# Another distribution of the side work over the slots of a two-layer attention kernel

## The chip, the cores and the metric

The kernel runs on one core of a Trainium2 chip. The metric is the device time of one execution in microseconds (us), of which three were taken. The engines have their own instruction streams, each worked off in the order in which it was written, and meet through semaphores: TensorE (PE, matmuls and transposes; PEld is its weight load), VectorE (DVE), ScalarE (ACT), GpSimd (POOL) and SyncE (SP, which issues the DMAs).

## The reference

Sixteen batches of 256 tokens with 256 features pass through two layers. Each layer adds a cross-attention and then a feed-forward part to `x`, both scaled by the tanh of a gate:

```python
x = x + jnp.tanh(g_xattn[0]) * _L0_xattn_ref(_layernorm(x), ctx_1024, ctx_1024, ...)   # CoPE attention
x = x + jnp.tanh(g_ffn[0])   * _L0_ffn_ref(_layernorm(x), ...)                        # 8 experts, top 2, one shared
x = x + jnp.tanh(g_xattn[1]) * _L1_xattn_ref(_layernorm(x), ctx_1024, ...)            # "cross"
x = x + jnp.tanh(g_ffn[1])   * _L1_ffn_ref(_layernorm(x), ...)                        # "gated"
```

The first attention has positions that depend on its content (CoPE), for each of 16 heads:

```python
gates = sigmoid(attn_logits)
pos = flip(cumsum(flip(gates, -1), -1), -1)
pos = minimum(pos, npos_max - 1)
logits_int = einsum('bhqd,dn->bhqn', query, pos_emb)
cope = take_along_axis(logits_int, ceil(pos)) * w + take_along_axis(logits_int, floor(pos)) * (1 - w)
scores = softmax(logits + cope)          # logits = Q K^T / sqrt(16)
```

The expert part, with `swiglu(h) = g * sigmoid(1.702 g) * (l + 1)` of the clipped even and odd entries, runs all nine experts on all tokens:

```python
h1 = einsum('td,efd->etf', xt, w1) + b1;  h3 = einsum('td,efd->etf', xt, w3) + b3
y = einsum('etf,edf->etd', swiglu(h1 * h3), w2) + b2
out = einsum('te,etd->td', cw, y) + shared expert        # cw is zero but for the two best experts
```

"Cross" is a plain 16-head attention. "Gated" is a self-attention with normalized queries, whose output is scaled per token by a sum of softmax gates.

## The kernel before, in words

Weights are transposed and laid out once, in the first 170 us. Then one block runs everything. Its unit is the slot: 277 of them, `SLOTS = G + H + LAG + 1`, with G = 256 heads (16 batches of 16) and LAG = 4.

**Core.** Slot s does the CoPE attention of head s, pipelined: scores of head s + 2 and the table product of head s + 1 on PE (`raw`, `table`), the gates of head s + 1 on ACT, masks, rises and six conditional moves of head s on DVE (L716, L695, L725), the position scan of head s + 1 (L687), then the scan and the sum of head s - 1 (L741, L747); POOL does four element-wise operations in the slot, from the masks on (L630, L634, L640, L644). Two hand-overs close the cycle: DVE's last move lets ACT copy the slope (L603); DVE's position scan lets ACT write `shift` (L556, `whole_part`), and the next slot's masks on DVE wait for that `shift`.

**Side.** Everything else of batch b (the output of the CoPE attention, experts, cross, gated) is written as four generators, one for each of PE, ACT, DVE and POOL, cut by `yield` into 110 pieces of the same numbering. Piece n of DVE uses what piece n of PE and ACT made. Pieces 0 to 3 close the CoPE attention and norm x; 4 to 21 are the experts, two pieces each (a gate piece: half an expert up and the clip L965; a linear piece: the other half, the tanh L895, L970, L972, L975 and the sum L981); 22 and 23 end them; then come, for cross and for gated, some pieces of projections, 16 pieces S (scores on PE, a row maximum of two heads on DVE at each second one, L1265), one for the maxima, 16 pieces V (scores again on PE, an exp on ACT, L1198; nothing on DVE; after each fourth one PE weighs the values, L364), one for the last of these, and three or four that turn heads to tokens (L1286), project and add to x. The side of batch b starts in slot 16 b + 20 and is spread over 16 slots and a bit of the next.

**Where in a slot.** `PLAN` gives for each of these slots two strings. The first has a letter for each piece on PE and ACT: F (first: on ACT behind the exps of the core and ahead of the copy `core_pT`, L595), M (middle: between that copy and slope and `shift`), L (last: behind `shift`, at the slot's end). The second has a digit for each piece on DVE: 0 to 4 is behind that move, 5 behind the position scan and ahead of the scan L741, 6 at the slot's end. The two strings of a slot need not hold the same pieces: DVE may be a piece behind. POOL does its pieces behind its core work.

**Ahead.** A third set of generators prepares the keys, queries and values of the next batch for the core, 16 pieces a batch, placed by `AHEAD` at the end of slots. Piece 3 and piece 4 hold a projection on PE, its copy on ACT and its second part on DVE (L319).

Of the kernel before, what the change touches and what calls it, by code (L numbers as in the profile page):

```python
# [30 lines left out]
B = 16  # L31
H = 16
# [6 lines left out]
NE = E + 1  # L39
F = 256  # L40
# [8 lines left out]
MOVES = (32, 16, 8, 4, 2, 1)  # L49
# [51 lines left out]

LAG = 4
MAXIMA = (5 * "F" + 12 * "M" + 4 * "L", "0" + 4 * "2" + 4 * "3" + 4 * "4" + 8 * "5")
VALUES = (6 * "F" + 5 * "L", 11 * "5")
PLAN = [("FMM", "136"), ("FFML", "245"), ("FFL", "135"), ("FFL", "135"), ("FFL", "135"), ("FFML", "1245"),
        ("FFL", "1245"), ("FFML", "1346"), MAXIMA, VALUES, ("FFFMLL", "000556"),
        ("FMM", "346"), ("FMM", "046"), MAXIMA, VALUES, ("FFFMLL", "000556"), ("F", "1")]
AHEAD = [1, 1, 1, 1, 1, 1, 0, 0, 2, 1, 1, 1, 2, 1, 1, 1]  # L110
G = B * H
SLOTS = G + H + LAG + 1


def side_plan(s):

    b, q = divmod(s - H - LAG, H)
    rest = PLAN[H] if q == 0 and 1 <= b <= B else ("", "")
    new = PLAN[q] if 0 <= b < B else ("", "")
    return rest[0] + new[0], rest[1] + new[1]  # L120


def side_pieces(s):

    groups = side_plan(s)[0]
    return groups.count("F"), groups.count("M"), groups.count("L")


def ahead_pieces(s):

    return AHEAD[s % H] if s >= 8 else 0

# [301 lines left out]
def core_tensor(nc, k, pe, side, ahead):  # L434
# [27 lines left out]
    table(0)  # L462
    raw(1)
    for s in range(SLOTS):
        first, middle, final = side_pieces(s)
        if 6 <= s < G + 3 and s % 4 == 2:
            values((s - 6) // 4)
        for _ in range(first):
            next(side)
        g = s - 2  # L470
        if 0 <= g < G:
            pe.wait_ge(sem["core_exp"], NT * (g + 1))
            if g >= 1:
                pe.wait_ge(sem["core_pT_ready"], g)
            if g >= 4 and g % 4 == 0:
                pe.wait_ge(sem["core_o_ready"], g // 4)
            transpose_tokens(nc, k, k.bank[3], k.core_prob).then_inc(sem["core_pT_psum"], 1)
        if s + 2 < G:
            raw(s + 2)
        for _ in range(middle):  # L480
            next(side)
        if s + 1 < G:
            table(s + 1)
        for _ in range(ahead_pieces(s)):
            next(ahead, None)
        for _ in range(final):
            next(side)


def ahead_scalar(nc, k, act, b):  # L490
# [36 lines left out]
def core_scalar(nc, k, act, side, ahead):  # L527
# [32 lines left out]
    keep_scores(0)  # L560
    whole_part(0)
    for s in range(SLOTS):
        first, middle, final = side_pieces(s)
        if s < G:
            act.wait_ge(sem["core_shift"], s + 1)
            if s >= 1:
# [6 lines left out]
        if 0 <= g < G:  # L573
            b, h = divmod(g, H)
# [7 lines left out]
        if 6 <= s < G + 3 and s % 4 == 2:  # L582
            n = (s - 6) // 4
# [13 lines left out]
        for _ in range(middle):  # L597
            next(side)
        if s < G:
            act.wait_ge(sem["core_moved"], s + 1)  # L600
# [18 lines left out]
def core_pool(nc, k, pool, side, ahead):  # L619
    sem = k.sem  # L620
    for s in range(SLOTS):
        g = s - 1
# [54 lines left out]
def core_vector(nc, k, dve, step, side, ahead):  # L677
# [1130 lines left out]
```

## Time and profile before

| | us |
|---|---|
| median of 3 runs | 5137.21 (5127.12 to 5143.57) |
| the profiled execution | 5137.21 |
| its span in the profile | 5135.5 |
| DVE busy | 3981.5 (78% of the span) |
| PE busy | 3439.1 (67%) |
| ACT busy | 2429.6 (47%) |
| POOL busy | 1385.9 (27%) |

The profiled execution is the one whose time is the median. Its span is 1.7 us shorter than its time. A slot starts, for what follows, where DVE starts the first masks (L716) of its head; times "at +6.9" are us from there.

### The profile page before, as it was taken

To read this page: it belongs to the slowest core of one execution; us is meant where nothing else is said; L and a number is where in the kernel's file an instruction comes from. 1 tells how busy PE (TensorE), PEld (TensorE's weight loads), DVE (VectorE), ACT (ScalarE), POOL (GpSimd) and SP (SyncE) were. 2 spreads that over 40 slices of the span, in tenths; PEclk is the share of its full clock that TensorE was granted. 3 is DMA by queue.
4 is the path that set the end of the run, shared out by engine and by line. 5 is a ranking of instruction groups with operands and counts; after the bars stand their busy time and mean duration, and the time that the engine had idled before them with its cause. 6 is when DMAs were issued, how large, how long until landed. Compare 5 with 4: busy or idle time off the path is not lost.

```text
span 5135.5 us, 64542 instructions
## 1 busy us (share of the span) xinstructions
PE 3439.1 (67%) x21126; PEld 2246.7 (44%) x21126; DVE 3981.5 (78%) x8619; ACT 2429.6 (47%) x5505; POOL 1385.9 (27%) x1125
## 2 busy tenths in 40 slices
PE   3347676766767667676766767667675766767676
PEld 2125354453535435354443535435363443635363
DVE  3699787787978778787887978778797887978753
ACT  2454544545444444444545445444544545455432
POOL 0342322323232232222223222232322223232200
PEclk7558686686867768687686957768586776867686
DMA  4000000000000000000000000000000000000000
GB/s 124 13 5 1 1 11 1 11 1 3 9 1 11 1 11 1 1 11 1 11 1 8 4 1 11 1 11 1 1 11 1 11 1 11 1 1 7 1 7 3
DMA packets 42691, 40.93 MB, mean 8 GB/s; under 512 B 6468, under 2 KB 42342, under 8 KB 42360
## 3 DMA queue, kind: packets, MB, share of 16 engines
q1 hardware_dynamic: 42360, 36.85, 2.3%
q8 instruction: 167, 2.74, 0.2%
q14 instruction: 164, 1.34, 0.1%
HBM read 32.64 MB, written 4.19 MB: 7 GB/s over the span
## 4 chain that ended last, share of the span: by engine, by line
DVE 44%; PE 24%; ACT 14%; issue 13%; POOL 2%; DVEq 0%; POOLq 0%; ACTq 0%; DMA 0%; SPq 0%
DVE banks L725 8%; DVE row_negmax L1265 5%; DVE u L954 4%; PE banks L364 4%; DVE masks L716 4%; PE banks L286 4%; PE banks L273 3%; DVE eg_eth L972 3%; DVE c L687 3%; PE banks L295 2%; DVE o L981 2%; PE banks L328 2%; DVE steps L741 2%; PE banks L802 2%; ACT core_prob L579 2%
## 5 line engine op out<-in xcount | busy, mean ns | idle before, releaser
L725 DVE COPY_PREDICATED banks<-masks,banks 128x448 f32<-128x448 int16 (+5 forms) x1536 | 1030.8, 671 | 35.9
L630 POOL TENSOR_TENSOR steps<-slope,rises 128x512 f32<-128x512 f32 x256 | 301.0, 1176 | 2722.5 <-DVE masks L716 2562.2
L802 PE MATMUL banks<-xn,w 128*128 128x256 f16 x6912 | 872.2, 289 | 88.2 <-ACT h L874 58.3
L802 PEld LDWEIGHTS banks<-xn,w 128*128 128x128 f16 x6912 | 703.0, 104 | 254.9 <-ACT h L874 67.4
L716 DVE TENSOR_SCALAR masks<-shift 128x512 int16<-128x512 int16 x1536 | 334.7, 289 | 156.5 <-ACT shift L556 152.3
L687 DVE TENSOR_TENSOR_SCAN c<-gate,cap 128x514 f32<-128x514 f32 x256 | 371.7, 1452 | 88.2 <-POOL neg_rest L640 87.1
L1265 DVE TENSOR_REDUCE row_negmax<-banks 128x4 f32<-128x1024 f32 x256 | 299.9, 1217 | 141.4 <-PE banks L349 141.4
L815 PE MATMUL banks<-w,a 128*128 128x256 f32 x1152 | 299.7, 407 | 80.2 <-DVE o L981 80.2
L644 POOL TENSOR_TENSOR partial<-partial,core_scores 128x512 f32<-128x512 f32 x256 | 350.4, 1369 | 0.1
L640 POOL TENSOR_TENSOR neg_rest<-shift,c 128x512 f32<-128x512 bf16 x256 | 295.9, 1156 | 183.1 <-ACT shift L568 105.7
L874 ACT ACTIVATE h<-banks,b 128x256 f32<-128x256 f32 x576 | 239.6, 467 | 198.4 <-PE banks L802 197.8
L634 POOL TENSOR_TENSOR partial<-slope,neg_rest 128x512 f32<-128x512 f32 x256 | 324.5, 1267 | 0.0
L451 PE MATMUL banks<-table,core_queries 64*128 64x256 f16 x512 | 122.2, 328 | 283.8 <-ACT slope L603 283.7
L741 DVE TENSOR_TENSOR_SCAN steps<-keep,steps 128x512 f32<-128x512 bf16 x256 | 309.1, 1207 | 0.5
L364 PE MATMUL banks<-a,v 128*32 128x256 f32 x768 | 163.2, 570 | 200.3 <-ACT xT L1198 200.3
L603 ACT ACTIVATE slope<-banks 128x512 f32<-128x512 f32 x256 | 152.4, 595 | 304.7 <-DVE banks L725 304.7
L273 PE MATMUL banks<-ident,core_prob 128*128 128x128 f32 x1024 | 224.1, 359 | 107.4 <-ACT core_prob L579 95.9
L895 ACT ACTIVATE eg_eth<-eg_eth 128x512 f32<-128x512 f32 x144 | 90.6, 630 | 423.7 <-DVE eg_eth L965 423.4
L1115 PE MATMUL banks<-eg_eth,h 64*128 64x256 f16 x1024 | 275.6, 383 | 21.8 <-ACT small L1185 17.5
L595 ACT ACTIVATE core_pT<-banks 128x512 f32<-128x512 f32 x256 | 152.9, 597 | 278.9 <-PE banks L273 278.2
L1116 PE MATMUL banks<-small,pick 64*128 64x256 bf16 x1024 | 278.7, 389 | 0.0
L815 PEld LDWEIGHTS banks<-w,a 128*128 128x128 f32 x1152 | 223.7, 203 | 120.5 <-DVE a L975 86.0
(262 smaller groups left out, 7686.5 us busy)
## 6 DMA issues: line engine op xcount, KB each, us to landing
stage<-in_L_ffn_w SPq DMA_DIRECT2D x16, 512.0 KB, 5.5
ahead<-in_ctx SPq DMA_DIRECT2D x32, 128.0 KB, 2.2
ahead<-in_x SPq DMA_DIRECT2D x32, 128.0 KB, 2.3
u<-in_ctx SPq DMA_DIRECT2D x32, 128.0 KB
x<-in_x SPq DMA_DIRECT2D x32, 128.0 KB
out<-x SPq DMA_DIRECT2D x32, 128.0 KB, 1.8
stage<-in_L_ffn_w SPq DMA_DIRECT2D x8, 256.0 KB, 6.1
stage<-in_L_ffn_sw SPq DMA_DIRECT2D x2, 512.0 KB, 4.2
```

The source lines that it names most:

```text
L273: last = nc.tensor.transpose(bank[:, c * S + t * P:c * S + (t + 1) * P], src[:, t, c * P:(c + 1) * P], k.ident[:])
L364: last = nc.tensor.matmul(bank[rows, group * S:(group + 1) * S], v[:, c, h * width:h * width + 32], pT[h % len(pT)][:, c, :], start=(c == ...
L630: nc.gpsimd.tensor_tensor(k.steps[:, g % 2], k.slope[:], k.rises[:, g % 2], ALU.mult)\
L634: nc.gpsimd.tensor_tensor(k.partial[:], k.slope[:], k.neg_rest[:], ALU.mult).then_inc(sem["core_steps"], 1)
L644: nc.gpsimd.tensor_tensor(k.partial[:], k.partial[:], k.core_scores[:, g % 3], ALU.add)\
L687: nc.vector.tensor_tensor_scan(k.c[:].rearrange(flat)[:, ::-1], k.gate[:].rearrange(flat)[:, ::-1], k.cap[:].rearrange(flat)[:, ::-1], 0.0 ...
L716: last = nc.vector.tensor_scalar(k.masks[:, n], k.shift[:, :, 0:S], b, None, ALU.bitwise_and)
L725: move = nc.vector.copy_predicated(tab[:, :, 0:S - b], k.masks[:, n, :, 0:S - b], tab[:, :, b:S])
L741: summed = step(nc.vector.tensor_tensor_scan(z.rearrange(flat)[:, ::-1], k.keep[:].rearrange(flat)[:, ::-1], z.rearrange(flat)[:, ::-1], 0 ...
L802: last = nc.tensor.matmul(k.bank[bank][:, f * S:(f + 1) * S], w[:, e, a, c, par, f * P:(f + 1) * P], k.x_parts[:, b, c, :], start=(n == 0) ...
L815: last = nc.tensor.matmul(k.bank[7][:, t * D:(t + 1) * D], k.a[:, e % 2, f, t * P:(t + 1) * P], k.w2[:, e, f, :], start=(f == 0), stop=(f ...
L1265: nc.vector.tensor_reduce(k.row_negmax[:, :, h - 1:h + 1].rearrange("p t h -> p h t"), both, axis=AX.X, op=ALU.max, negate=True).then_inc( ...
```

## The change

`PLAN` and its strings go, and with them the third place (L) on PE and ACT and the last place (6) on DVE. In their place stands a list of 110 weights, `PIECE_TIMES`; the pieces are cut into 16 runs of about equal weight, one for each slot, and all four engines get the same pieces in the same slot. Of the n pieces of a slot, PE and ACT do the first (2n + 1) // 3 at F and the rest at M; DVE spreads the n evenly over the six places 0 to 5. LAG goes from 4 to 3, and the last slot, which was there for the piece that the plan left over, goes: 275 slots. `AHEAD` starts in slot 5 instead of 8 of each batch. No instruction of the computation is added or removed.

```diff
+PHASES = [0.5] * (H + 1) + [1.4] * (H + 1)
+PIECE_TIMES = [4] * (4 + 2 * NE) + [2] * 2 + [6] * 4 + PHASES + [5] * 3 + [3.5] * 7 + PHASES + [4] * 4
...
-LAG = 4
-MAXIMA = (5 * "F" + 12 * "M" + 4 * "L", "0" + 4 * "2" + 4 * "3" + 4 * "4" + 8 * "5")
-VALUES = (6 * "F" + 5 * "L", 11 * "5")
-PLAN = [("FMM", "136"), ("FFML", "245"), ("FFL", "135"), ("FFL", "135"), ("FFL", "135"), ("FFML", "1245"),
...
+LAG = 3
+PIECES = [0] * H
+for at in range(len(PIECE_TIMES)):
+    PIECES[int((sum(PIECE_TIMES[:at]) + PIECE_TIMES[at] / 2) * H / sum(PIECE_TIMES))] += 1
+FIRST = [(2 * n + 1) // 3 for n in PIECES]
+AHEAD = [1, 1, 0, 1, 1, 2] + [1] * (H - 6)
 G = B * H
-SLOTS = G + H + LAG + 1
+SLOTS = G + H + LAG
...
 def side_pieces(s):
-    groups = side_plan(s)[0]
-    return groups.count("F"), groups.count("M"), groups.count("L")
+    return (PIECES[(s - LAG) % H], FIRST[(s - LAG) % H]) if s >= H + LAG else (0, 0)
 def ahead_pieces(s):
-    return AHEAD[s % H] if s >= 8 else 0
+    return AHEAD[s % H] if s >= 5 and s < G + 5 else 0
...
@@ core_scalar and core_tensor: the middle and the last place
-        for _ in range(middle):
+        for _ in range(pieces - first):
             next(side)
...
-        for _ in range(final):
-            next(side)
...
@@ core_vector
-        for _ in range(places.count(str(n))):
+        for _ in range((n + 1) * pieces // len(MOVES) - n * pieces // len(MOVES)):
             next(side)
```

The pieces of the 16 side slots, numbered 0 to 15 from the one in which a batch's side starts:

| slot | before, PE and ACT | now, pieces | now, of them at F | what they are now |
|---|---|---|---|---|
| 0 | 3 | 4 | 3 | end of CoPE, norm |
| 1 to 5 | 4, 3, 3, 3, 4 | 3, 4, 4, 3, 4 | 2, 3, 3, 2, 3 | all 18 expert pieces |
| 6 | 3 | 4 | 3 | end of experts, cross norm, projections |
| 7 | 4 | 6 | 4 | cross stacks, 4 S |
| 8 | 21 | 19 | 13 | 12 S, maxima at F; V0 to V5 at M |
| 9 | 11 | 10 | 7 | V6 to V12 at F; V13 to V15 at M |
| 10 | 6 | 4 | 3 | heads to tokens, x |
| 11 | 3 | 4 | 3 | gated norm, projections |
| 12 | 3 | 11 | 7 | gated stacks, 8 S |
| 13 | 21 | 16 | 11 | 8 S, maxima, V0, V1 at F; V2 to V6 at M |
| 14 | 11 | 10 | 7 | V7 to V13 at F; V14, V15 and the last weighing at M |
| 15 | 6, and 1 in the next | 4 | 3 | heads to tokens, gates, x |

The first place is ACT's order in a slot of V pieces of the cross attention. `core_pT`, `slope` and `shift` belong to the core, `core_queries` to the ahead work; `a`, `xn`, `xT`, `ctxT` and `o` are the six buffers that the exps of V pieces write, and `u` is the copy of weighed values. Before:

```order
L595 ACTIVATE core_pT<-banks 128x512
L603 ACTIVATE slope<-banks 128x512
L556 ACTIVATE shift<-c,floor 128x2x256
L335 ACTIVATE core_queries<-banks 128x2x256
L1198 ACTIVATE xT<-banks 128x512
L1198 ACTIVATE ctxT<-banks 128x512
L1191 ACTIVATE u<-banks 128x256
L1198 ACTIVATE o<-banks 128x512
L1198 ACTIVATE a<-banks 128x512 x2
L568 ACTIVATE shift<-shift 128x512
```

Now (slot 9; lines have other numbers in the changed kernel: L585 is the old L595, L593 slope, L546 `shift`, L1185 the exp of a V piece):

```order
L585 ACTIVATE core_pT<-banks 128x512
L1185 ACTIVATE a<-banks 128x512
L1185 ACTIVATE xn<-banks 128x512
L1178 ACTIVATE u<-banks 128x256
L1185 ACTIVATE xT<-banks 128x512
L593 ACTIVATE slope<-banks 128x512
L546 ACTIVATE shift<-c,floor 128x2x256
L327 ACTIVATE core_keys<-banks 128x2x256
L558 ACTIVATE shift<-shift 128x512
```

The exps of V pieces that stood behind `shift` now stand ahead of it.

The second place is DVE's order in the slot that turns the heads of the cross attention to tokens (`rsum`, `o`). Before:

```order
L725 COPY_PREDICATED banks<-masks,banks 128x2x254
L725 COPY_PREDICATED banks<-masks,banks 128x2x255
L687 SCALAR_TENSOR_TENSOR c<-gate,cap 128x514
L1286 RECIPROCAL rsum<-banks 128x16
L1287 TENSOR_TENSOR o<-banks,rsum 128x256
L1286 RECIPROCAL rsum<-banks 128x16
L1287 TENSOR_TENSOR o<-banks,rsum 128x256
L741 SCALAR_TENSOR_TENSOR steps<-keep,steps 128x512
```

Now (L713 is the move, L675 the position scan, L1273 and L1274 the old L1286 and L1287):

```order
L713 COPY_PREDICATED banks<-masks,banks 128x2x248
L1273 RECIPROCAL rsum<-banks 128x16
L1274 TENSOR_TENSOR o<-banks,rsum 128x256
L1273 RECIPROCAL rsum<-banks 128x16
L1274 TENSOR_TENSOR o<-banks,rsum 128x256
L713 COPY_PREDICATED banks<-masks,banks 128x2x252
L713 COPY_PREDICATED banks<-masks,banks 128x2x254
L713 COPY_PREDICATED banks<-masks,banks 128x2x255
L675 SCALAR_TENSOR_TENSOR c<-gate,cap 128x514
```

The piece moved from behind the position scan to behind the third move, and PE's and ACT's part of it is no longer behind V pieces in the same slot.

## Rows read from the trace of the kernel before

**Rows 1.** The page: busy times, and the chain by engine.

```profile
PE 3439.1 (67%) x21126; PEld 2246.7 (44%) x21126; DVE 3981.5 (78%) x8619; ACT 2429.6 (47%) x5505; POOL 1385.9 (27%) x1125
DVE 44%; PE 24%; ACT 14%; issue 13%; POOL 2%; DVEq 0%; POOLq 0%; ACTq 0%; DMA 0%; SPq 0%
```

**Rows 2.** Windows: stretch and its length, busy by engine, granted clock, DMA.

```profile
340.60:350.20 9.60, 4.79 (x28) 1.97 (x28) 9.24 (x20) 5.84 (x14) 4.73 (x4) 0.50 0.00 0
2600.81:2620.79 19.98, 13.16 (x91) 10.05 (x90) 19.46 (x40) 5.79 (x12) 5.29 (x4) 0.92 0.00 1
2663.83:2687.35 23.52, 13.30 (x86) 6.73 (x85) 18.31 (x33) 9.71 (x22) 4.84 (x4) 0.53 0.00 1
2777.57:2790.24 12.67, 8.73 (x87) 3.95 (x85) 9.26 (x20) 10.07 (x23) 4.75 (x4) 0.85 0.01 2
```

**Rows 3.** Waits of DVE: line, releaser, total us, times, longest.

```profile
DVE rsum L1286 <- PE banks L373: 208.1, 32, 20.3
DVE masks L716 <- ACT shift L556: 152.3, 32, 5.9
DVE row_negmax L1265 <- PE banks L349: 141.4, 32, 6.3
DVE ahead L319 <- ACT ahead L311: 118.0, 32, 6.3
DVE c L687 <- POOL neg_rest L640: 87.1, 29, 3.4
DVE u L1226 <- PE banks L295: 25.2, 16, 5.7
```

**Rows 4.** Timeline of ACT: start, duration, line, output and input.

```profile
2782.19 0.19 ACT L579 ACTIVATION_READ_ACCUMULATOR core_prob<-steps,negmax 128x1 f32 x1
2788.44 0.60 ACT L595 ACTIVATE core_pT<-banks 128x512 f32<-128x512 f32 x1 [1.25 <-PE banks L273]
2789.41 0.73 ACT L556 ACTIVATE shift<-c,floor 128x512 int16<-128x512 f32 x1
2791.10 0.59 ACT L1198 ACTIVATE xT<-banks 128x512 f32<-128x512 f32 x1
2795.93 0.60 ACT L1198 ACTIVATE a<-banks 128x512 f32<-128x512 f32 x1 [2.50 <-PE banks L1116]
2796.43 0.62 ACT L568 ACTIVATE shift<-shift 128x512 bf16<-128x512 int16 x1
```

**Rows 5.** Timeline of DVE in the same slot and the next.

```profile
2787.06 0.08 DVE L747 DVE_READ_ACCUMULATOR2_ANT negmax<- 128x1 f32 x1
2790.24 1.31 DVE L716 TENSOR_SCALAR masks<-shift 128x512 int16<-128x512 int16 x6 [3.09 <-ACT shift L556]
2798.39 2.22 DVE L687 TENSOR_TENSOR_SCAN c<-gate,cap 128x514 f32<-128x514 f32 x1 [2.38 <-POOL neg_rest L640]
2805.62 0.26 DVE L1286 RECIPROCAL rsum<-banks 128x16 f32<-128x16 f32 x1 [5.01 <-PE banks L373]
```

**Rows 6.** Timeline of expert slots from 2600.81 on, all engines.

```profile
2600.40 0.19 ACT L579 ACTIVATION_READ_ACCUMULATOR core_prob<-steps,negmax 128x1 f32 x1
2604.89 1.64 DVE L972 SCALAR_TENSOR_TENSOR eg_eth<-eg_eth 128x512 f32<-128x512 f32 x1
2609.14 1.97 PE L815 MATMUL banks<-w,a 128*128 128x256 f32 x8 [3.12 <-DVE o L981]
2612.39 2.79 PE L802 MATMUL banks<-xn,w 128*128 128x256 f16 x24 [0.53 <-ACT h L874]
2613.42 0.68 DVE L972 SCALAR_TENSOR_TENSOR eg_eth<-eg_eth 128x512 f32<-128x512 f32 x1
2624.49 0.81 DVE L970 TENSOR_SCALAR xT<-u 128x512 f32<-128x512 f32 x1
```

**Rows 7.** DVE's x of each batch: one row for all 16, and batch 14's.

```profile
L1335 DVE TENSOR_TENSOR x<-x,bo_gated x16: 691/692/693, 678.5 to 5131.0; 128x512 f32<-128x512 f32 x16
4927.52 0.69 DVE L1335 TENSOR_TENSOR x<-x,bo_gated 128x512 f32<-128x512 f32 x1
```

More of the change, by code:

```diff
@@ L100 @@
 }
-LAG = 4
-MAXIMA = (5 * "F" + 12 * "M" + 4 * "L", "0" + 4 * "2" + 4 * "3" + 4 * "4" + 8 * "5")
-VALUES = (6 * "F" + 5 * "L", 11 * "5")
-PLAN = [("FMM", "136"), ("FFML", "245"), ("FFL", "135"), ("FFL", "135"), ("FFL", "135"), ("FFML", "1245"),
-        ("FFL", "1245"), ("FFML", "1346"), MAXIMA, VALUES, ("FFFMLL", "000556"),
-        ("FMM", "346"), ("FMM", "046"), MAXIMA, VALUES, ("FFFMLL", "000556"), ("F", "1")]
-AHEAD = [1, 1, 1, 1, 1, 1, 0, 0, 2, 1, 1, 1, 2, 1, 1, 1]
-G = B * H
-SLOTS = G + H + LAG + 1
[L115 to L120, printed above, removed]
+LAG = 3
[4 more added lines that the diff above has]
+AHEAD = [1, 1, 0, 1, 1, 2] + [1] * (H - 6)
+G = B * H
+SLOTS = G + H + LAG
 def side_pieces(s):
-    groups = side_plan(s)[0]
-    return groups.count("F"), groups.count("M"), groups.count("L")
+    return (PIECES[(s - LAG) % H], FIRST[(s - LAG) % H]) if s >= H + LAG else (0, 0)
 def ahead_pieces(s):
-    return AHEAD[s % H] if s >= 8 else 0
+    return AHEAD[s % H] if s >= 5 and s < G + 5 else 0
 def raised_by(b):
@@ L464, in core_tensor @@
     for s in range(SLOTS):
-        first, middle, final = side_pieces(s)
+        pieces, first = side_pieces(s)
         if 6 <= s < G + 3 and s % 4 == 2:
@@ L562, in core_scalar @@
     for s in range(SLOTS):
-        first, middle, final = side_pieces(s)
+        pieces, first = side_pieces(s)
         if s < G:
@@ L596, in core_scalar @@
                 .then_inc(sem["core_pT_ready"], 1)
-        for _ in range(middle):
+        for _ in range(pieces - first):
             next(side)
@@ L607, in core_scalar @@
             next(ahead, None)
-        for _ in range(final):
-            next(side)
 def ahead_pool(nc, k, pool, b):
@@ L648, in core_pool @@
             pool.wait_ge(sem["core_rest"], s + 1)
-        for _ in side_plan(s)[1]:
+        for _ in range(side_pieces(s)[0]):
             next(side)
@@ L696, in rises, with some_pieces @@
             .then_inc(sem["core_rises"], 1)
-    def some_pieces(places, n):
-        for _ in range(places.count(str(n))):
+    def some_pieces(pieces, n):
+        for _ in range((n + 1) * pieces // len(MOVES) - n * pieces // len(MOVES)):
             next(side)
@@ L709, in core_vector @@
     for s in range(SLOTS):
-        places = side_plan(s)[1]
-        if H + LAG <= s < SLOTS - 1 and s % H == LAG:
+        pieces, _ = side_pieces(s)
+        if s >= H + LAG and s % H == LAG:
             head_sums(s // H - 1)
@@ L727, in core_vector @@
                     moved = step(move, wait=False)
-                    some_pieces(places, n)
+                    some_pieces(pieces, n)
                 else:
@@ L732, in core_vector @@
             for n in range(len(MOVES) - 1):
-                some_pieces(places, n)
+                some_pieces(pieces, n)
         if s + 1 < G:
             scan(s + 1)
-        some_pieces(places, len(MOVES) - 1)
+        some_pieces(pieces, len(MOVES) - 1)
         g = s - 1
@@ L751, in core_vector @@
             dve.wait_ge(sem["core_z_ready"], NT * (g + 1))
-        some_pieces(places, len(MOVES))
         for _ in range(ahead_pieces(s)):
```

## The prediction

> **What bounds the kernel now.** Read first the page's busy times and its chain. DVE is busy 78% of the span and holds 44% of the chain; PE has 67% and 24%, ACT 47% and 14% [rows 1]. No engine is full, so neither busy time alone nor one wait sets the time. Then cut the span: DVE ends batch 0 at 678.5, batch 14 at 4927.5 and batch 15 at 5131.0 [rows 7]. Between the first two lie 14 batches at (4927.5 - 678.5) / 14 = 303.5 us; the last 203.5 us are batch 15's side work without a core. The middle is what to explain: 16 slots, 19.0 us each. A slot with no side work is 9.6 us, of which DVE is busy 9.2 [rows 2]: the core alone already fills DVE. With side work a slot is DVE's core part, plus DVE's side part, plus what DVE waits. The expert slot from 2600.81 is 19.98 us with DVE busy 19.46; the slot of maxima from 2663.83 is 23.52 with 18.31; the slot of V pieces from 2777.57 is 12.67 with 9.26 [rows 2]. So expert slots are DVE-bound, the attention slots wait.
>
> The list of DVE's waits says for whom. In the 15 batches that run beside the core: masks for ACT's `shift` 152.3 / 15 = 10.2 us a batch; `rsum` for PE's heads 5.0 at each of two places, 10.0 (its total of 208.1 has the last batch's waits in it, up to 20.3 each); row maxima for PE 141.4 / 16 = 8.8; the second part of the ahead keys and queries 118.0 / 15 = 7.9; the position scan for POOL 87.1 / 15 = 5.8; the gated queries 25.2 / 16 = 1.6 [rows 3, 5]. That is 44 us of 303.5. The change removes no work, so its effect is what it does to these waits, to what DVE's operations last beside POOL, and to the number of slots.
>
> **The slots.** One slot less stands ahead of the first side work (LAG 3 for 4), and it is a bare one: -9.6 us [rows 2]. The slot dropped at the end held one piece with nothing beside it, which now stands a slot earlier in the same chain: 0. The 203.5 us at the end keep their order on each engine, without a core to interleave: 0, with bounds of -5 and +5.
>
> **V pieces ahead of `shift`, a loss.** Before, in a slot of V pieces ACT did six at F, then `core_pT`, slope and `shift`, and five more behind it at L. DVE has nothing of its own in V pieces and is done at +9.6 (2787.06 plus 0.1, less the slot's start at 2777.57 [rows 2]). `core_pT` started at +10.9, the next masks 1.8 later, 3.1 of it waited [rows 4, 5]. Five V pieces took from 2791.10 to 2796.43, 1.1 us each, more than the exp's own 0.6, since PE's scores and its weighings pace them [rows 4]. Now slot 9 has seven V at F, so `core_pT` comes at +10.9 + 1.1 = +12.0; three V at M are 3.3, and the 1.8 follow: masks at +17.1, DVE done at +9.6, a wait of 7.5. Slot 14 has in its M two V and the last weighing with its copy, for which I take 2.2 + 2.3: masks at +18.3, wait 8.7. Both find ACT late, for its ahead copy now stands behind a `shift` that DVE was waiting for; 0.7 each. In slot 8 DVE has six row maxima (1.14 each) and 0.9 of small ones on top and is done at +17.3; the maxima reach ACT at +14; then transposes 1 and six V, 6.6, and slope and `shift`, 1.3: masks at +22.9, wait 5.6. Slot 13 in the same way: DVE done at +15.1, maxima at ACT at +11, two V, transposes, five V (7.7 + 1), 1.3: +21.0, wait 5.9. Slot 6, where the cross projections are at M, waits 2.5. Sum 7.5 + 8.7 + 1.4 + 5.6 + 5.9 + 2.5 = 31.6, against 10.2 before: **+21**. Bounds: at the exp's own pace of 0.6 the 17 pieces at M cost 8.5 less, +13; at the half clock that the maxima slot had (0.53 [rows 2]) a fifth more, +26.
>
> **What the lag of DVE behind the L pieces cost, a gain.** V pieces at L ran into the next slot: ACT's copy of `shift` (L568) came at 2796.43, 6.2 after the masks, so POOL's `neg_rest` was late and the scan waited 2.38; and the heads followed three more pieces at F, so `rsum` waited 5.01 [rows 4, 5]. Now nothing stands behind `shift` but one ahead piece: the scan's 5.8 go. In slot 10 only the last weighing precedes the heads: ACT's copy at about +5.5, eight transposes 1.5 to 2, DVE there at +3.6 (masks 1.5, three moves 2.1): it waits 3 for the cross, and nothing for the gated, whose last weighing lies a slot earlier: 3 for 10.0. Together **-13**; bounds -9 and -15.
>
> **Ahead, a gain.** The keys' projection starts when the last move has released slope and table. Before, DVE had a short piece and its two scans to do meanwhile. Now slots 4 and 5 have a linear expert piece (3.5 us) at place 5 behind the move. Of 7.9 I leave 1.5: **-6**; bounds -2 and -7.9.
>
> **Gated norm and row maxima.** The norm needs POOL's power, and POOL is at its four core operations until about +6.9 (its 5 us of work [rows 2] start behind the masks). At place 1 instead of 3, DVE waits 2.6 for it instead of 0.9; then the query projection, with only one move to cover it, 3.6 for 1.6; the gated gates about 1 more for ACT; a piece at M before `shift` 1 more: **+6**. The stacks of keys and queries run in the same slot as the first maxima, so the wait for scores stays as it was, at two places of about 4.4: 0; bounds -3 and +4.
>
> **Experts.** 18 pieces sit in five slots, not in six and a bit. Slots here are bound by DVE and its work is the same, so the sum over slots is too: 0. ACT is ahead of DVE (its exps ended at 2600.59, before the masks at 2600.81 [rows 6]), so a linear piece at place 1, whose tanh now stands at F of the same slot, does not wait. PE needs for two experts a slot 4 x 2.79 + 2 x 1.97 = 15.1 [rows 6], with core and ahead about 18.5, under the 21 of DVE. T pieces in slot 0 wait some 2 more for the projection. **+2**; bounds 0 and +12 (PE at half clock, below).
>
> **POOL beside DVE.** The same operation of a linear piece took 1.64 at 2604.89, while POOL was at work, and 0.68 at 2613.42 [rows 6]. Two such operations make a linear piece at place 1 or 2 cost 1.9 more. Before, three of nine stood there; now four (experts 1, 3, 5, 7). A clip beside POOL took 0.81 at 2624.49 [rows 6]; if half of that is POOL, as with L972, the four gate clips that now stand at places 1 and 2 cost 0.4 each more, 1.6. Together 3.5, of which I take **+3**; bounds 0 and +6.
> On this the Trainium skill (page "SBUF — State Buffer", section "Who interferes with whom") says that a DVE instruction with two SBUF inputs, or a `tensor_scalar` in a two-port mode, takes a port pair as an exclusive lock against GpSimd, and that the one that issues first holds it for its whole instruction. By that rule each of the four clips could wait for a whole POOL operation, some 1.2, instead of 0.4, and the term would be +6 instead of +3. The trace agrees that a clip waits, by 0.4 in the row shown.
>
> **Sum.** A batch: 21 - 13 - 6 + 6 + 2 + 3 = +13. Times 15, less 9.6: +185. From the profiled execution's 5137.21 (1.7 over its span, and the median of the runs itself) that is 5322; I say **5320**, 3.6% slower.
>
> **Rivals.**
> 1. *Faster: the late pieces were the cost.* Place: ACT behind `shift`. If PE has the scores of V pieces ready, so that they run at ACT's 0.6, the first term is +13; if the ahead waits go whole and the others lie at their low ends (-15, -7.9, +3, 0, 0), the batch is -7, and the time 5137 - 105 - 10 = 5022. It turns faster as soon as the V term is below about +9 (21 - 13, and 0.6 a batch for the slot less) with the other terms as I have them. For it: 23 us a batch of waits are really removed. Against: 1.1 a piece was measured with PE's scores already three pieces ahead.
> 2. *PE becomes the bound of the expert slots.* At half clock the 15.1 become near 25, over DVE's 21: 4 us in five slots, +20 a batch: 5320 + 300 = 5620. For: the clock was half in the maxima slots. Against: it was 0.92 in the expert slot [rows 2].
> 3. *The waits only move.* DVE's work is fixed and each wait removed comes back elsewhere: 5137 - 10 = 5127. For: the engines are all below 80%. Against: V pieces at M hold up `shift` in four slots and DVE has no work there to cover it.
>
> **How the numbers follow.** My forecast with its bounds 0.67, rival 1 0.16, rival 2 0.07, rival 3 0.10. The forecast's own range adds the bounds in part: 0 to +22 a batch, 5130 to 5460. The whole range takes in rival 3 and the nearer half of the PE case: 5120 to 5480. A measurement tells about 0.3% (15 us) from no change. Faster: rival 1 and the lower side of rival 3, 0.18; same 0.07; slower 0.75.
>
> **What would show it.** Slots of V pieces (9 and 14) of 17 to 19 us where one was 12.7, masks waiting for `shift` near 30 us a batch, some 450 in all; the waits of the scan for `neg_rest` almost gone; `rsum` under 100 in all; the ahead second parts under 40; DVE's busy time up by about 30. If the masks' waits stay under 250, the V term is wrong; if PE's share in the expert slots is over 95% and DVE waits there for L802, rival 2 is right.

## The result, and the profile after

The changed kernel takes 5250.49 us (median of 4, 5247.47 to 5251.86); the kernel before, measured beside it, 5135.41. The ratio is 1.0224 (95% 1.021 to 1.0236): 115 us slower, where the forecast of 5320 meant 185 more. The page of the changed kernel, with busy times and the chain, answers [rows 1]:

```profile
span 5250.2 us, 64557 instructions
PE 3337.5 (64%) x21126; PEld 2217.6 (42%) x21126; DVE 3946.1 (75%) x8619; ACT 2428.4 (46%) x5505; POOL 1397.6 (27%) x1125
DVE 44%; PE 26%; issue 12%; ACT 12%; POOL 3%; DVEq 0%; POOLq 0%; ACTq 0%; DMA 0%; SPq 0%
```

DVE is busy 35 us less than before and the span is 115 longer: the loss is waiting alone. The list of DVE's waits (line, releaser, total us, times, longest) answers [rows 3]. Old L716 is L704, old L1265 L1252, old L1286 L1273, old L319 L311, old L1226 L1213:

```profile
DVE masks L704 <- ACT shift L546: 434.8, 90, 8.2
DVE row_negmax L1252 <- PE banks L341: 159.7, 32, 5.9
DVE x L1021 <- PE banks L287: 99.4, 32, 5.0
DVE rsum L1273 <- PE banks L365: 97.5, 25, 19.0
DVE xn L251 <- POOL side_rstd L257: 60.1, 48, 2.0
DVE u L1213 <- PE banks L287: 59.9, 16, 5.7
DVE ahead L311 <- ACT ahead L303: 15.4, 4, 6.6
DVE c L675 <- ACT gate L530: 1.0, 1, 1.0
```

The wait for `shift` rose by 282.5 (152.3 before). `rsum` fell by 110.6, the ahead parts by 102.6, and the position scan no longer waits for POOL (87.1 before). Two lines are new in size: `x` (27.3 before) and the gated queries `u` (25.2 before). The list is nearly what was forecast (some 450, under 100, under 40, gone). As the experiments show, it is not yet the cause.

The windows of the changed kernel in one steady batch (columns as in [rows 2]) are slots 0, 8, 9, 10, 11, 12 and 14:

```profile
2560.57:2579.41 18.84, 11.18 (x39) 8.31 (x40) 13.43 (x33) 6.46 (x16) 5.43 (x5) 0.61 0.14 43
2717.90:2739.46 21.56, 10.47 (x67) 4.48 (x68) 15.67 (x30) 7.38 (x17) 4.73 (x4) 0.50 0.00 1
2739.46:2755.89 16.43, 10.16 (x87) 5.28 (x86) 9.23 (x20) 11.59 (x26) 4.72 (x4) 0.71 0.00 0
2755.89:2772.99 17.10, 12.05 (x67) 7.12 (x65) 11.44 (x26) 7.64 (x18) 4.72 (x4) 0.61 0.00 1
2772.99:2795.16 22.17, 11.53 (x53) 8.31 (x54) 15.00 (x33) 8.55 (x20) 10.86 (x6) 0.73 0.00 0
2795.16:2818.55 23.39, 10.74 (x60) 5.01 (x58) 17.67 (x29) 10.82 (x23) 5.98 (x4) 0.50 0.00 1
2838.92:2856.28 17.36, 10.76 (x100) 5.17 (x98) 9.24 (x20) 11.32 (x25) 4.74 (x4) 0.74 0.00 1
```

Length less DVE's busy time is what a slot waits: 5.4, 5.9, 7.2, 5.7, 7.2, 5.7 and 8.1. Slots 9 and 14, of V pieces, are 16.4 and 17.4 long (17 to 19 forecast). Before, the one in [rows 2] was 12.7, but that was a short one: over the batches slots 9 and 14 had a mean of 14.5 and 14.9. ACT in slot 9, its timeline from `core_pT` on, and then DVE around the slot:

```profile
2752.25 0.60 ACT L585 ACTIVATE core_pT<-banks 128x512 f32<-128x512 f32 x1 [1.26 <-PE banks L265]
2752.80 0.60 ACT L1185 ACTIVATE a<-banks 128x512 f32<-128x512 f32 x1
2754.51 0.63 ACT L593 ACTIVATE slope<-banks 128x512 f32<-128x512 f32 x1
2754.99 0.76 ACT L546 ACTIVATE shift<-c,floor 128x512 int16<-128x512 f32 x1
...
2739.42 1.31 DVE L704 TENSOR_SCALAR masks<-shift 128x512 int16<-128x512 int16 x6 [5.64 <-ACT shift L546]
2745.10 1.83 DVE L675 TENSOR_TENSOR_SCAN c<-gate,cap 128x514 f32<-128x514 f32 x1
2748.88 0.08 DVE L735 DVE_READ_ACCUMULATOR2_ANT negmax<- 128x1 f32 x1
2755.85 1.31 DVE L704 TENSOR_SCALAR masks<-shift 128x512 int16<-128x512 int16 x6 [6.88 <-ACT shift L546]
```

DVE is done at 2748.96 and starts masks 6.9 later. `core_pT` came at +12.8 (12.0 forecast). The three V pieces behind it, with a copy of weighed values, took 1.7 in all and not 3.3: ACT waits for PE at none of them. The masks came at +16.4 instead of +17.1. In slot 8 the wait was 5.6, as forecast to the tenth.

### The profile page after: what moved, and what is told of

It reads as the page before. It is cut to its first block, busy times and chain, and to the rows that moved or that the text cites. A ratio compares the mean times of both kernels' runs of the same rounds, so it can differ in the third digit from the quotient of the medians.

```text
span 5250.2 us, 64557 instructions
## 1 busy us (share of the span) xinstructions
PE 3337.5 (64%) x21126; PEld 2217.6 (42%) x21126; DVE 3946.1 (75%) x8619; ACT 2428.4 (46%) x5505; POOL 1397.6 (27%) x1125
## 4 chain that ended last, share of the span: by engine, by line
DVE 44%; PE 26%; issue 12%; ACT 12%; POOL 3%; DVEq 0%; POOLq 0%; ACTq 0%; DMA 0%; SPq 0%
DVE banks L713 7%; DVE row_negmax L1252 5%; DVE masks L704 4%; PE banks L287 4%; DVE u L941 4%; DVE steps L729 4%; PE banks L356 4%; PE banks L265 3%; PE banks L789 3%; DVE c L675 3%; PE banks L320 3%; DVE eg_eth L959 2%; PE banks L278 2%; DVE o L968 2%; DVE steps L735 2%
## 5 line engine op out<-in xcount | busy, mean ns | idle before, releaser
L713 DVE COPY_PREDICATED banks<-masks,banks 128x448 f32<-128x448 int16 (+5 forms) x1536 | 1028.1, 669 | 28.3
L789 PE MATMUL banks<-xn,w 128*128 128x256 f16 x6912 | 852.5, 285 | 111.2 <-ACT h L861 111.2
L704 DVE TENSOR_SCALAR masks<-shift 128x512 int16<-128x512 int16 x1536 | 334.7, 288 | 438.5 <-ACT shift L546 434.8
L1252 DVE TENSOR_REDUCE row_negmax<-banks 128x4 f32<-128x1024 f32 x256 | 306.1, 1215 | 159.7 <-PE banks L341 159.7
L675 DVE TENSOR_TENSOR_SCAN c<-gate,cap 128x514 f32<-128x514 f32 x256 | 341.6, 1335 | 1.0 <-ACT gate L530 1.0
L729 DVE TENSOR_TENSOR_SCAN steps<-keep,steps 128x512 f32<-128x512 bf16 x256 | 310.6, 1213 | 2.1
L802 PE MATMUL banks<-w,a 128*128 128x256 f32 x1152 | 277.8, 384 | 50.0 <-DVE o L968 49.8
L341 PE MATMUL banks<-h,eg_eth 64*128 64x256 f16 x1024 | 160.4, 406 | 234.4 <-DVE row_negmax L1252 209.5
L585 ACT ACTIVATE core_pT<-banks 128x512 f32<-128x512 f32 x256 | 152.7, 596 | 271.2 <-PE banks L265 270.7
L941 DVE SCALAR_TENSOR_TENSOR u<-banks,b,h 128x256 f32<-128x256 f32 x576 | 249.3, 474 | 33.5 <-PE banks L789 25.8
L569 ACT ACTIVATE core_prob<-steps,negmax 128x256 f32<-128x256 f32 x512 | 254.1, 501 | 28.8 <-DVE negmax L735 28.8
L1102 PE MATMUL banks<-eg_eth,h 64*128 64x256 f16 x1024 | 254.5, 370 | 10.0 <-ACT small L1172 8.1
L1103 PE MATMUL banks<-small,pick 64*128 64x256 bf16 x1024 | 255.0, 374 | 0.0
L265 PE MATMUL banks<-ident,core_prob 128*128 128x128 f32 x1024 | 207.7, 339 | 69.0 <-ACT core_prob L569 58.6
```

The lines of the kernel that those rows point to most:

```text
L265: last = nc.tensor.transpose(bank[:, c * S + t * P:c * S + (t + 1) * P], src[:, t, c * P:(c + 1) * P], k.ident[:])
L675: nc.vector.tensor_tensor_scan(k.c[:].rearrange(flat)[:, ::-1], k.gate[:].rearrange(flat)[:, ::-1], k.cap[:].rearrange(flat)[:, ::-1], 0.0 ...
L729: summed = step(nc.vector.tensor_tensor_scan(z.rearrange(flat)[:, ::-1], k.keep[:].rearrange(flat)[:, ::-1], z.rearrange(flat)[:, ::-1], 0 ...
L789: last = nc.tensor.matmul(k.bank[bank][:, f * S:(f + 1) * S], w[:, e, a, c, par, f * P:(f + 1) * P], k.x_parts[:, b, c, :], start=(n == 0) ...
L941: nc.vector.scalar_tensor_tensor(k.u[:, par, f, :], k.bank[5 + m % 2][:, f * S:(f + 1) * S], k.b3[:, par, f, e:e + 1], k.h1[:, m % 2, f, : ...
L1252: nc.vector.tensor_reduce(k.row_negmax[:, :, h - 1:h + 1].rearrange("p t h -> p h t"), both, axis=AX.X, op=ALU.max, negate=True).then_inc( ...
```

## The experiments

All kernels below have the instructions of the kernel before, with places written as plan strings: the first string of a slot is PE and ACT, the second DVE. The changed kernel in this form has the same order on each engine; its strings are `AFT`, those of before are `BEFORE`. The kernel before was measured again beside each set of runs, at 5129.9 to 5141.6, and each ratio is against that; a difference between kernels of different sets can be some 10 us off.

**v_last.** The V pieces of the changed kernel go from M to L, behind `shift`:

```diff
+for q in (8, 9, 13, 14):
+    PLAN[q] = (AFT[q][0].replace("M", "L"), AFT[q][1])
```

> The changed kernel with one edit: in slots 8, 9, 13 and 14 the V pieces that stand at M (ahead of ACT's shift) on PE and ACT stand at L (behind it). Theory (V pieces ahead of shift hold DVE up): the masks' waits in these four slots, 26.5 us a batch in the changed kernel, fall to about 8 (slots 9 and 14 keep what seven V at F cost); in return ACT is late in the next slot, so the scan's wait for neg_rest comes back (5 to 6 a batch) and rsum waits 4 more: net -8 a batch, about 5130 us. Rival (waits only move, DVE's work sets the period): all of it comes back elsewhere, 5220 to 5280 us.

5282.6 us, ratio 1.029 (1.0273 to 1.0308): 32 slower than the changed kernel, where about 120 faster had been expected. Its waits, and DVE's position scan in slot 9:

```profile
DVE masks L729 <- ACT shift L569: 265.3, 75, 8.5
DVE rsum L1299 <- PE banks L386: 173.7, 32, 20.1
DVE row_negmax L1278 <- PE banks L362: 172.1, 32, 7.0
DVE c L700 <- POOL neg_rest L653: 93.4, 29, 3.4
...
2753.61 2.22 DVE L700 TENSOR_TENSOR_SCAN c<-gate,cap 128x514 f32<-128x514 f32 x1 [3.24 <-POOL neg_rest L653]
```

Masks fell by 169.5; `rsum` rose by 76.2, the scan by 92.4 and the row maxima by 12.4. In the mean over batches slot 8 is 16.0 for 21.6, then slots 9 and 10 are 20.2 and 18.5 for 16.3 and 16.9: 54.7 for 54.8 in sum. I read this so: in this packing the work of 16 V pieces on PE and ACT has a length of its own, and while DVE has nothing beside it DVE waits for it, under one name or another. That the V term is a cost that L would give back is refuted.

**before_v_middle.** The reverse in the kernel before:

```diff
-MAXIMA = (5 * "F" + 12 * "M" + 4 * "L", ...)
-VALUES = (6 * "F" + 5 * "L", ...)
+MAXIMA = (5 * "F" + 16 * "M", ...)
+VALUES = (6 * "F" + 5 * "M", ...)
```

> The kernel before with one edit: in its four slots of V pieces the L pieces of PE and ACT stand at M, ahead of shift. Theory: the masks' waits go from 152 us in all to about 400, neg_rest's 87 go to under 10 and rsum's fall by some 90, since ACT is on time in the next slot: net +5 to +8 a batch, 5210 to 5250 us. Rival (the V pieces at M are covered, the cost of the change lies in how the experts and projections are packed): 5110 to 5160 us.

5196.18, ratio 1.0121 (1.0104 to 1.0137): +63, between the two expected ranges. Masks 362.8 (+210.5), `rsum` 139.9 (-68.2), and the scan's wait for POOL gone (-87.1). The waits named changed by 55 together. In the packing of before the placement does cost, but a third of what its own label says; in the changed packing it costs nothing (v_last).

**before_ahead_new** and **after_ahead_old.** Only the ahead pieces change places:

```diff
-AHEAD = [1, 1, 1, 1, 1, 1, 0, 0, 2, 1, 1, 1, 2, 1, 1, 1]      # from slot 8
+AHEAD = [1, 1, 0, 1, 1, 2] + [1] * 10                          # from slot 5
```

> The kernel before with one edit: the ahead pieces stand where the change puts them (from slot 5 of a batch, not 8). Theory (a long piece on DVE behind the move covers the ahead projections, whichever slot that is): the keys' and queries' second parts then follow linear expert 3 and gate expert 5 at place 5; their waits of 118 us in all fall to 30 to 60: 5050 to 5090 us. Rival (the time comes back as other waits): 5120 to 5150 us.

> The changed kernel with one edit: the ahead pieces stand where they stood before (from slot 8). Theory: the second parts of keys and queries fall into slots 7 and 8, behind one row maximum of 1.2 us, and wait 80 to 120 us in all again, part of it in the shadow of the wait for shift: 5290 to 5340 us. Rival (the place does not matter): 5240 to 5260 us.

The new places in the kernel before: 5087.53, ratio 0.9913 (0.9897 to 0.993), 46 faster. The old ones in the changed kernel: 5397.48, ratio 1.0519 (1.0501 to 1.0537), 147 slower than with the new, and 57 above the expected range. The ahead waits of the one, then three waits of the other, the last of them PE's own:

```profile
DVE ahead L333 <- ACT ahead L325: 31.6, 18, 6.6
...
DVE ahead L332 <- ACT ahead L324: 157.8, 32, 9.2
DVE u L967 <- PE banks L815: 100.9, 63, 3.9
PE banks L377 <- DVE core_v L685: 63.2, 15, 4.2
```

In the kernel before, 118.0 became 31.6, but the row maxima rose by 31.7 (173.1). In the changed packing the old places give two losses at once: ahead 157.8 for 15.4, and the halves of the experts (`u`, L967) 100.9 for 25.8. Of the 100.9, 57.7 fall in slot 3, and the row of PE shows why: DVE copies the next batch's values (`core_v`) only at the end of slot 2, PE waits 4.2 for that copy in each of 15 batches, and slot 3's experts stand behind it in PE's order. So the ahead term had the right sign and about the right size, and its gain hides how much the packing itself costs.

**before_ahead_lag3**, **first_after** and **last_after** complete a square: all four have the new AHEAD and LAG 3, and differ in the places of the first 65 pieces (slots 0 to 10) and of the last 45.

```diff
+LAG, AHEAD = 3, [1, 1, 0, 1, 1, 2] + [1] * 10
+PLAN = BEFORE                      # before_ahead_lag3
+PLAN = AFT[:11] + BEFORE[11:]      # first_after
+PLAN = BEFORE[:11] + AFT[11:]      # last_after
```

> The kernel before with the ahead places of the change and LAG 3. One bare slot less: 5087.5 less 9.6 is 5078 us, if nothing else hangs on the lag. The ahead projections now lie one side slot later, behind gate pieces 5 and 7 (1.3 us) at place 5 instead of linear 3 and gate 5: if the cover theory of the ahead waits holds, their waits of 31.6 us in all rise by 20 to 60, and the time is 5095 to 5135.

> The changed kernel, but from slot 11 on (gated preparation, maxima, values) the places of the kernel before; pieces 0 to 64 lie as in the changed kernel. Theory C (V pieces at M or L is a wash; what the change loses is the preparation of an attention packed into one slot in lockstep, where each engine waits for the one before it): DVE's idle time in slots 11 and 12 falls from 13.1 to about 4 us a batch, that in 13 to 15 rises by 2: 5110 to 5160 us. Theory V (V pieces ahead of shift): the masks' waits of the gated half go (about 14 a batch) and scan and rsum come back by half (7): 5120 to 5170 too; they part in which waits go: under C those of slots 11 and 12, under V those of 13 and 14 with no net return in 15. Rival (waits only move): 5230 to 5260.

> The kernel before with the ahead places and the lag of the change, and from slot 11 on also the changed places; pieces 0 to 64 lie as before. Theory C: 5087.5 less 9.6 for the slot, plus 7.5 us a batch of idle time in slots 11 and 12: 5170 to 5210 us. Theory that the loss is in the experts and the cross half: 5080 to 5110 us.

| us | last 45 as before | last 45 as now |
|---|---|---|
| first 65 as before | 5043.76 (ratio 0.9833, 0.9816 to 0.9849) | 5125.08 (0.9988, 0.9979 to 0.9998) |
| first 65 as now | 5191.02 (1.0124, 1.0107 to 1.0141) | 5250.49 |

The places alone cost 5250.5 - 5043.8 = 207 us: the first part 147 or 125, the last 81 or 59. The rest of the change, AHEAD and LAG, is a gain of some 86 to 92 (5043.8 against the kernel before measured beside it, 5129.9, or in the first set, 5135.4); their sum is the +115. And the top left kernel is the best of all: 1.7% faster than before, 4% faster than the changed one. It was expected at 5078 at best: LAG 3 on top of the new AHEAD gave 44 us, of which the bare slot was to be 9.6. Its four largest waits:

```profile
DVE rsum L1300 <- PE banks L387: 205.1, 32, 20.3
DVE row_negmax L1279 <- PE banks L363: 152.3, 32, 7.1
DVE masks L730 <- ACT shift L570: 150.8, 31, 5.6
DVE c L701 <- POOL neg_rest L654: 85.0, 29, 3.5
```

The row maxima are 20.8 lower than in before_ahead_new (173.1) and the gates' logits (`glog`) 18.2 lower, while the scan's wait is 13.6 higher. The second parts of the ahead work wait 32.2 for 31.6, where 20 to 60 more had been expected because shorter pieces of DVE now stand ahead of them: that the length of that piece decides these waits, as the prediction had it, is not borne out here. The fastest kernel keeps `rsum` (205.1 for 208.1) and the scan's wait (85.0 for 87.1) almost in full, both of which the change removes or halves.

first_after and last_after, too, lie outside what theory C gave them (5110 to 5160 and 5170 to 5210). In first_after DVE waits 3.9 a batch in slots 11 and 12 for 13.1, as that theory says, and 18.7 in slots 13 to 15 for 18.0, which speaks against theory V; but its busy time is 42.6 higher (3988.7), and so the gain is 59 and not 90 to 140. last_after, at 5125, lies nearer to the rival of its expectation, which puts the loss into the experts and the cross half: the larger share is there.

Mean slots of the best and of the changed kernel show where the 13.7 us a batch are (us, and in brackets what DVE waits of it; piece 110 of before lies in slot 0):

| slots | places as before, LAG 3, new AHEAD | changed kernel | what differs |
|---|---|---|---|
| 0 to 5 | 112.6 (7.6) | 121.9 (11.0) | slot 0 holds the closing of CoPE; 22 pieces for 20 |
| 6, 7 | 35.2 (2.3) | 35.6 (10.0) | end of experts, projections, stacks, 4 S for none |
| 8 to 10 | 61.0 (20.9) | 54.8 (18.4) | S and V of cross |
| 11, 12 | 32.1 (3.7) | 45.8 (13.1) | gated preparation; now 8 S too |
| 13 to 15 | 59.3 (19.5) | 55.6 (18.0) | S and V of gated |

The slots 8 to 10 and 13 to 15, of S and V pieces, are shorter now, not longer (they hold fewer S). DVE waits 16.6 us a batch more in sum; slots 0, 6, 7, 11 and 12 alone, where the work is a chain through PE, ACT, DVE and POOL, wait 20.7 more.

**own_plan** has the best kernel's preparation, and V pieces and heads as near the change's as this allows:

```diff
+PLAN = BEFORE[:8] + [(5*"F"+12*"M"+7*"L", ...), (7*"F"+3*"M", 10*"5"), ("FFFM","1245")] + BEFORE[11:13] + [(5*"F"+12*"M"+8*"L", ...), (7*"F"+3*"M", 10*"5"), ("FFFM","1245")]
```

> A version of my own: slots 0 to 7, 11 and 12 as before, all 16 S pieces in one slot as before with the V pieces that follow at L, then ten V pieces (seven at F, three at M), then the heads to tokens at F with DVE behind the third move, as changed; ahead places and lag as changed. By theory C it has the preparation of before and the cheaper heads of the change: rsum's waits fall to about 110, the masks' stay near 250: 5020 to 5090 us. Rival (V pieces cost the same wherever they stand): 5070 to 5140.

5067.36, ratio 0.9876 (0.986 to 0.9892). `rsum` is halved to 99.5, masks doubled to 310.6, and it is 24 slower than the best: this arrangement of V pieces and heads is no gain either, though the two waits moved by 106 and 160.

**after_q01**, **after_q11** and **after_q67** each mend one of the chained slots in the changed kernel:

```diff
+PLAN[0], PLAN[1] = ("FMM", "136"), ("FFMM", "2455")        # after_q01, was ("FFFM", "1245"), ("FFM", "135")
+PLAN[11] = ("FFFL", "3466")                                # after_q11, was ("FFFM", "1245")
+PLAN[6], PLAN[7] = ("FFFML", "11346"), ("FFFFM", "12345")  # after_q67, moves the stacks of cross
```

> The changed kernel with one edit: the first four pieces of a batch (heads, projection, x and norm, xT and logits) are no longer all in slot 0; three stand there as before (DVE behind moves 2 and 4 and at the slot's end), the fourth goes to slot 1. Theory C (a chain of preparation in one slot, in lockstep, leaves DVE waiting): DVE's idle time in slot 0 falls from 5.5 to about 2, the waits of the x update from 99 us in all to about 50: 5190 to 5215 us. Rival (waits only move): 5240 to 5260.

> The changed kernel with one edit: in slot 11 (gated norm and projections) DVE does the norm behind the fourth move instead of the second and the query part at the slot's end instead of behind the fifth move, and the key stacks of PE and ACT go from M to L. Same pieces in the same slot. Theory C: query waits fall from 59.9 us in all to about 25, side_rstd's from 60 to 44, and shift is not held up: 5190 to 5215 us. Rival (it is the number of pieces in the slot, not their places): 5240 to 5260.

> The changed kernel with one edit: the piece with the cross key stacks goes from slot 7 to the end of slot 6 (L on PE and ACT, the slot's end on DVE), so that slot 7 begins with the query stacks. Theory C: the cross row maxima wait about 3 us less (159.7 us in all to about 115): 5200 to 5225 us. Rival: 5240 to 5260.

*after_q01*: 5164.48, ratio 1.0045 (1.0028 to 1.0061), 86 faster than the changed kernel and 26 below the expected range, by the pieces of two slots. In the changed kernel, slot 0, DVE and PE; then the same in after_q01:

```profile
2563.32 0.75 DVE L918 TENSOR_TENSOR o<-banks,core_rsum 128x256 f32<-128x256 f32 x2
2569.74 0.75 DVE L1021 SCALAR_TENSOR_TENSOR x<-banks,tanh_g,x 128x512 f32<-128x512 f32 x1 [3.64 <-PE banks L287]
...
2565.92 3.78 PE L287 MATMUL banks<-wo_cope,h 128*128 128x256 f32 x8 [0.69 <-ACT h L845]
2570.35 1.06 PE L265 MATMUL banks<-ident,core_prob 128*128 128x128 f32 x4
```

```profile
2519.61 3.78 PE L308 MATMUL banks<-wo_cope,h 128*128 128x256 f32 x8 [0.69 <-ACT h L871]
2514.98 1.12 PE L286 MATMUL banks<-ident,core_prob 128*128 128x128 f32 x4 [3.33 <-ACT core_prob L592]
2523.81 0.75 DVE L1047 SCALAR_TENSOR_TENSOR x<-banks,tanh_g,x 128x512 f32<-128x512 f32 x1
```

The chain from `o` to `x` is 6.4 us (2563.3 to 2569.7): four transposes 1.1, a copy 0.6, a projection 3.78 and the gaps between. The changed kernel gives it three moves as cover (2.1) and waits 3.64; it also holds the core's transposes of `core_prob` behind it on PE, at +9.8. With `x` at place 6, four moves and both scans stand between, nothing waits, and the core's transposes go first (+0.8). The slot is 14.2 for 18.9, with one piece less, and slot 1 takes that piece without growing (20.2 for 20.6). Of the 86, DVE's idle time makes 68, of which `x` gives 54 (45.6 for 99.4), and its busy time 18 (3928.1). Places and number of pieces changed together here; after_q11 changes places alone.

*after_q11*: 5202.03, ratio 1.0121 (1.0104 to 1.0138), 48 faster, as expected. DVE in slot 11 of the changed kernel, then of after_q11:

```profile
2780.19 0.73 DVE L251 TENSOR_SCALAR xn<-x,side_mean_var,side_rstd 128x256 f32<-128x256 f32 x2 [2.02 <-POOL side_rstd L257]
2786.61 0.69 DVE L1213 TENSOR_TENSOR u<-banks,bq_gated 128x512 f32<-128x512 f32 x1 [3.64 <-PE banks L287]
```

```profile
2754.87 0.73 DVE L272 TENSOR_SCALAR xn<-x,side_mean_var,side_rstd 128x256 f32<-128x256 f32 x2 [0.91 <-POOL side_rstd L278]
2761.35 0.69 DVE L1239 TENSOR_TENSOR u<-banks,bq_gated 128x512 f32<-128x512 f32 x1 [1.25 <-PE banks L308]
```

It is the same figure: a norm that POOL finishes, then a projection 5.7 us behind it (2780.9 to 2786.6), covered by three moves (2.1), or by two moves, two scans and the sums.

*after_q67*: 5248.19, ratio 1.021 (1.0193 to 1.0227), within 3 us of the changed kernel: a miss. Slot 6 fell from 17.9 to 16.6 and slot 7 rose from 17.7 to 19.6; its row maxima:

```profile
DVE row_negmax L1278 <- PE banks L362: 197.9, 32, 8.5
```

38 more than in the changed kernel: the stacks come later, so the first scores do too. What the 7.7 us of added waiting in slots 6 and 7 need is open; moving the stacks alone is not it.

**before_ahead_lag2** goes one slot further from the best:

```diff
-LAG = 3
+LAG = 2
```

> The places of the kernel before, the ahead places of the change, and LAG 2 instead of 3: one more bare slot less (-9.6), all side work one slot earlier against the core's heads and the ahead pieces. If only the bare slot counts: 5034 us. The step from 4 to 3 gave 44 us, not 10, so the phase against the ahead pieces counts as well and could give 30 either way: 5005 to 5065.

5134.93, ratio 0.9989 (0.998 to 0.9999): 91 slower than with LAG 3, where a further gain had been expected. Its waits:

```profile
DVE row_negmax L1279 <- PE banks L363: 190.2, 32, 9.3
DVE ahead L333 <- ACT ahead L325: 75.5, 31, 6.5
```

The ahead waits are 43 more and the row maxima 38 more than with LAG 3; the two profiled spans differ by 70 (5119.1 and 5048.7). LAG thus acts as a phase of the side work against the ahead pieces, which are counted from the batch's first core slot, and it does so both ways: 4, 3 and 2 give 5087.5, 5043.8 and 5134.9. From 4 to 3 the ahead waits did not move, and why the row maxima follow LAG was not isolated.

## Why the prediction held, point by point

The sign and the range held; the forecast was 70 us too high. With the forecast's 9.6 for the slot, the whole is (5250.5 - 5135.4 + 9.6) / 15 = 8.3 a batch. By the steps of the sum, measured from the waits and durations of the two traces:

| term | forecast | measured |
|---|---|---|
| V pieces ahead of `shift` | +21 | +18.8 |
| late L pieces (`rsum`, scan) | -13 | -13.2 |
| ahead parts | -6 | -6.8 |
| gated norm, queries, gates | +6 | +4.1 |
| row maxima | 0 | +1.2 |
| experts, pieces of slot 0, x | +2 | about +5.9 |
| POOL beside DVE | +3 | about -2.4 |
| sum | +13 | +7.6; the whole is +8.3 |

- **The slot, -9.6, did not come.** The update of x that ends a batch's side stands in the kernel before at 678.5 for batch 0 and at 4927.5 for batch 14 ([rows 7]). Here are batch 13 of before, then batches 0 (with the last), 13 and 14 of the changed kernel:

```profile
4658.82 0.69 DVE L1335 TENSOR_TENSOR x<-x,bo_gated 128x512 f32<-128x512 f32 x1
L1322 DVE TENSOR_TENSOR x<-x,bo_gated x16: 691/692/694, 673.0 to 5245.7; 128x512 f32<-128x512 f32 x16
4755.59 0.69 DVE L1322 TENSOR_TENSOR x<-x,bo_gated 128x512 f32<-128x512 f32 x1
5046.49 0.69 DVE L1322 TENSOR_TENSOR x<-x,bo_gated 128x512 f32<-128x512 f32 x1
```

  Batch 0 ends 5.5 earlier. The next 13 batches last 4082.6 for 3980.3, 7.9 more each, near the sum's 7.6. Batch 14 lasts 290.9 for 268.7, which is 22.2 more, and batch 15 lasts 199.2 for 203.5. So beyond the 7.9 a batch the ends are worth -5.5 + 14.3 - 4.3 = +4.5, not -9.6. The 256 heads of the core remain: a bare slot less at the start, with the side work begun one slot sooner, means one more core slot beside the side work of batch 14. That this is what batch 14 pays for is an inference; batch 14 also grew by 3.8 and 5.0 us when LAG alone went from 4 to 3 and from 3 to 2. And the prediction's 303.5 a batch had batch 14 in its mean; without it a batch of before is 306.2.
- **V pieces.** Slots 8, 9, 13 and 14 waited 5.6, 6.9, 6.6 and 7.8 for `shift`, forecast 5.6, 8.2, 5.9 and 9.4; slot 6 2.4 for 2.5. The rate of 1.1 a piece was a mean over five pieces, of which ACT waited 2.50 for PE ahead of the last ([rows 4]) and ran the others 0.5 apart; the pieces at M now ran at 0.5 to 0.6. As a count of waits the term was right. As a cause it was not: v_last gives nothing back.
- **POOL beside DVE** is the term of the batch with the wrong sign. DVE's timeline of the changed kernel, a linear piece at place 1 in slot 2, the one at place 2 in slot 5, and the position scan of slot 10:

```profile
2604.04 1.64 DVE L959 SCALAR_TENSOR_TENSOR eg_eth<-eg_eth 128x512 f32<-128x512 f32 x1
2669.33 0.68 DVE L959 SCALAR_TENSOR_TENSOR eg_eth<-eg_eth 128x512 f32<-128x512 f32 x1
2765.53 1.22 DVE L675 TENSOR_TENSOR_SCAN c<-gate,cap 128x514 f32<-128x514 f32 x1
```

  Three linear pieces of nine take 1.64, as before, all at +4.1; the fourth, which I had put beside POOL, began at +6.6, 0.2 behind POOL's last operation, and took 0.68. And the position scan got faster, 341.6 for 371.7 in all: in slots 10 and 15 it ran beside a late POOL and took 2.22 ([rows 5]); now POOL is on time and it takes 1.22 there. DVE's busy time, forecast up by 30, fell by 35. I had followed the side operations beside POOL and forgotten that the core's own scan was one of them. On this the Trainium skill (page "SBUF — State Buffer", section "Who interferes with whom") says that a DVE instruction with two SBUF inputs contends with a GpSimd instruction that reads SBUF, and that the port pair between them is an exclusive lock. The 1.64 for 0.68 here agrees in kind.
- **Experts and slot 0, +2 for 5.9.** The text had "some 2 more for the projection" for slot 0. DVE waits 3.64 there, and the copy of slot 10 waits 2.5 at the same line; the row reads 99.4 for 27.3. The cover was counted by place and not in us: three moves are 2.1 beside a chain of 6.4.
- **Rivals.** The second (PE bound) did not come: in an expert slot of the changed kernel (2599.98 to 2620.00) PE is busy 16.18 of 20.02 us at a granted clock of 0.91, and over the span its share fell to 64%. The third (waits only move) failed for the change as a whole and holds for V pieces against L. The first, that the late pieces were the cost, failed: their waits went (-13.2 a batch) and the kernel got slower, and the best kernel keeps them.

The terms match the labels of the waits, and the labels mislead on the cause. The prediction put +21 of its +13 on V pieces; moving them back loses 32 us more, while early places in slots 0 and 11, priced together at +8 a batch with the gated term in it, gave back 86 and 48 us (5.7 and 3.2 a batch) when undone. Whether these two repairs add up with each other was not tried; if they do, they are 134 of the 207 us that the places cost, and the rest stays open.

## What to carry to other kernels

Before calling a wait a cost, ask what else fills that time when it goes: a chain on PE and ACT with no work beside it on the bounding engine was paid here under whichever name came last. A preparation that passes through three engines wants its steps far apart in the bounding engine's order, measured in us against the chain's own length (6.4 here), with the long core operations between; an even spread of pieces over places gives it short ones. And move one table at a time: the new AHEAD with LAG 3 and the old places, 5043.76, was inside this change all along.

## What the runs showed of the hardware

- The same DVE operation of 128x512 with two inputs took 0.68 or 1.64, and the position scan 1.22, 1.83 or 2.22; the long ones stood beside POOL's element-wise operations of 128x512. Not every POOL instruction does this: in slot 11 of the changed kernel the scan at 2791.26 took 1.22 while POOL was in its 5.43 us power for `rnorm` (128x32, from 2788.82).
- TensorE's granted clock was 0.50 in slots 8 and 12, of row maxima, and 0.71 and 0.74 in those of V pieces (9 and 14). Before, slot 8 had 0.53 and slot 14 had 0.85 ([rows 2]), but slot 9 of the same batch had 0.69, so a lower clock in the V slots is not shown.
